# Eight-core graph network: second graph's transposed x in its own buffer, six masked slots on GpSimd, reordered programs

## Chip, cores, metric

One Trainium2 chip, 8 cores. Each core runs the same program on two of the 16 graphs; the cores exchange nothing. The time is device microseconds of the slowest core, and the comparison is between the medians of repeated runs.

## What is computed

`x` is (16, 512, 128), `adj` is (16, 512, 512) of zeros and ones. Four graph layers follow each other, each added to its input and normalised:

```python
x = _layernorm(x + L0(x, adj))   # 8-head attention where adj | adj.T | eye allows, Wo, layernorm, FF 512, layernorm
x = _layernorm(x + L1(x, adj))   # graph attention: softmax over adj of leaky_relu(el_i + er_j), times h = x W
x = _layernorm(x + L2(x, adj))   # four relations r = 1..4: (adj == r) @ x @ weight[r], + bias
x = _layernorm(x + L3(x, adj))   # two rounds of elu(x w_root + b + ((adj == 1).T x / degree) w_rel)
```

## The kernel before

A core holds two graphs, g = 0 and 1, of 512 nodes in four tiles of 128. Each engine has a list of pieces written out by hand (`PE_PROGRAM`, `ACT_PROGRAM`, `DVE_PROGRAM`, `POOL_PROGRAM`, `SP_PROGRAM`), which it works strictly in order; a piece `attn.T.5@0` is piece 5 of step T of graph 0. Semaphores join the engines: a piece that waits holds up all that stands behind it on its engine. The second graph's work is woven into the first one's.

In the attention TensorE forms 32 score tiles per graph, two to a piece (S, line 637). VectorE adds the mask `barred` to each and takes row maxima (line 1130). The maxima are turned (M, line 644), negated by ScalarE into `shift`, and the scores are formed again transposed with the shift added (T, lines 660 and 664). Eight slots of four heads each stand for a group of heads and a tile of keys; a slot is two T pieces. The exponents come from ScalarE (line 929) into `probs`, four buffers used in turn by the slots. Forbidden pairs are dropped in one of two ways. Slots listed in `MASKED[g]` are multiplied with the 0/1 tile `allowed` on GpSimd after the exponent (line 1404). For the others TensorE adds `barred` with two identity matmuls for each T piece (line 670). The weighted sums (V, line 685) follow, and ScalarE may overwrite a `probs` buffer when the V of four slots earlier is done. Score tiles use five PSUM banks in turn.

Loads: `codes` hold adj and its transpose (GpSimd's queue, line 1354 for graph 0 in four tiles, line 1351 for graph 1 in one). The transposed x, `x_turned`, is one buffer for both graphs: graph 0's comes early on ScalarE's queue, and graph 1's on SyncE's queue (line 534) after graph 0's three projections (lines 582, 586, 559) have read it. SyncE then issues the bias rows, the large part of the weights, and x of both graphs. Graph 1's codes wait for eight score tiles. The weights are first read by the fold (`prep.fold`, lines 573 to 575). The pieces of the first and second layer are called `mid`, those of the last two `late`; VectorE makes the relation masks (line 1253, `rel_mask`) and the mask of ones (line 1261, `is_one`).

Of the kernel before, what the change touches and what calls it, by code (L numbers as in the profile page):

```python
# [58 lines left out]
MASKED = ((0, 2, 4, 6), (0, 2, 4, 6))  # L59
# [9 lines left out]
def order(text):  # L69
# [42 lines left out]
    attn.T.0@1 attn.C.1@0 attn.T.1@1 attn.T.2@1 attn.T.3@1 attn.T.4@1 attn.T.5@1 mid.back.0@0 attn.T.6@1 attn.T.7@1
    mid.back.1@0 mid.rstd.0@0 attn.T.8@1 attn.T.9@1 attn.T.10@1 mid.z.0@0 attn.T.11@1 mid.rstd.1@0 attn.T.12@1
    mid.ff1.0@0 mid.z.1@0 mid.ff1.1@0 mid.ff1.2@0 attn.T.13@1 mid.ff1.3@0 attn.M.1@1 mid.rstd.2@0 attn.T.14@1
    mid.rstd.3@0 attn.T.15@1 attn.T.16@1 attn.T.17@1 mid.rstd.4@0 attn.T.18@1 attn.T.19@1 mid.rstd.5@0 mid.y1.0@0
    attn.T.20@1 attn.T.21@1 attn.T.22@1 mid.y1.1@0 attn.T.23@1 attn.T.24@1 attn.T.25@1 attn.T.26@1 mid.score.0@0
    attn.T.27@1 attn.T.28@1 attn.C.0@1 attn.T.29@1 mid.score.1@0 mid.h.0@0 attn.T.30@1 attn.T.31@1 mid.score.2@0
    mid.gat_exp.0@0 mid.score.3@0 mid.gat_exp.1@0 mid.h.1@0 mid.gat_turn.0@0 mid.gat_exp.2@0 mid.gat_turn.1@0
    mid.gat_exp.3@0 mid.gat_turn.2@0 attn.C.1@1 mid.gat_turn.3@0 mid.rstd.6@0 mid.back.0@1 mid.high.0@0 mid.back.1@1
    mid.rstd.7@0 mid.rstd.0@1 mid.high.1@0 mid.z.0@1 mid.rstd.1@1 mid.ff1.0@1 mid.ff1.1@1 mid.z.1@1 late.agg.0@0  # L120
    late.agg.1@0 mid.ff1.2@1 mid.rstd.2@1 mid.ff1.3@1 late.degree.0@0 mid.rstd.3@1 mid.rstd.4@1 late.agg.2@0
    late.agg.3@0 late.degree.0@1 mid.rstd.5@1 mid.y1.0@1 late.rstd.0@0 late.rstd.1@0 mid.y1.1@1 late.high.1@0
    late.y3.0@0 late.high.0@0 mid.score.0@1 mid.score.1@1 mid.score.2@1 mid.score.3@1 mid.h.0@1 late.near.0@0
    mid.gat_exp.0@1 mid.h.1@1 mid.gat_exp.1@1 late.near.1@0 mid.gat_turn.0@1 late.elu.0@0 mid.gat_turn.1@1
    mid.gat_exp.2@1 late.part1.0@0 late.elu.1@0 mid.gat_exp.3@1 mid.gat_turn.2@1 late.part1.1@0 mid.gat_turn.3@1
    late.part2.0@0 mid.rstd.6@1 late.part2.1@0 late.h1.0@0 mid.high.0@1 late.near.2@0 mid.rstd.7@1 late.near.3@0
    mid.high.1@1 late.agg.0@1 late.elu.2@0 late.agg.1@1 late.elu.3@0 late.agg.2@1 late.agg.3@1 late.rstd.2@0
# [49 lines left out]
def build(nc, x, xT, adj, weights, vec_rows, vec_cols, out):  # L177
    with ExitStack() as ctx:
# [343 lines left out]
        def _(sp):  # L522
# [971 lines left out]
```

## Time and profile before

| | |
|---|---|
| median of 3 runs | 195.45 us (194.37 to 213.6) |
| profiled execution | 194.94 us |
| its span, slowest core | 193.1 us (cores 187.7 to 193.1) |
| busy on that core | TensorE 165.7 us (86%), VectorE 142.6 (74%), ScalarE 114.2 (59%), GpSimd 65.4 (34%) |
| data moved | 5.99 MB in 2464 packets |

The span runs from the first to the last instruction of a core. Matmuls are pipelined, so a busy TensorE is not one at its peak. A row of the timeline gives the start in microseconds from the span's start, the duration, engine, line, operation, the tile written and the tile read, with equal neighbours merged (x2 is two instructions), and in brackets how long the engine stood idle before and what released it. Lines are those of the kernel before.

### The profile page before, as it was taken

How to read it: one execution, taken by the hardware profiler on the slowest of the kernel's cores; microseconds unless marked ns; L12 is line 12 of the kernel's file. 1: busy time of each engine (PE TensorE's matmuls, PEld its weight loads, DVE VectorE, ACT ScalarE, POOL GpSimd, SP SyncE). 2: the span in 40 equal slices, each digit the busy share in tenths (PEclk: the TensorE clock that was granted, in tenths of full speed). 3: DMA queues.
4: the chain of work that ended last, by engine and by line, in shares of the span. 5: the costliest groups of instructions: out<-in, count | busy, mean ns of one | idle time of the engine just before them, and what ended most of it. 6: DMA issues, size and time to landing. Idle time of an engine off the chain costs nothing.

```text
span 193.1 us, 3133 instructions; the slowest of 8 cores (187.7 to 193.1 us)
## 1 busy us (share of the span) xinstructions
PE 165.7 (86%) x1012; PEld 101.3 (52%) x1012; DVE 142.6 (74%) x461; ACT 114.2 (59%) x269; POOL 65.4 (34%) x80
## 2 busy tenths in 40 slices
PE   7878409799999999999989998899869999997750
PEld 2225102454634436468243495587648996566550
DVE  4369904886989788894959959957897697675765
ACT  2281002787557557774879975478776973625732
POOL 5695000276267987375359000650000002000000
PEclk9996555999999999999999999999975999999996
DMA  6880999200000000000000000000000000010001
GB/s 124 68 138 0 153 233 300 79 0 0 0 3 2 3 0 0 3 0 0 0 3 2 0 2 3 0 0 0 3 2 0 0 3 0 0 54 2 3 0 54
DMA packets 2464, 5.99 MB, mean 31 GB/s; under 512 B 400, under 2 KB 912, under 8 KB 2192
## 3 DMA queue, kind: packets, MB, share of 16 engines
q0 software_dynamic: 720, 2.10, 8.1%
q1 hardware_dynamic: 1584, 3.43, 5.8%
q10 hardware_dynamic: 144, 0.26, 0.4%
q8 instruction: 8, 0.13, 0.3%
q14 instruction: 8, 0.07, 0.2%
HBM read 7.36 MB, written 0.52 MB: 41 GB/s over the span
## 4 chain that ended last, share of the span: by engine, by line
PE 61%; DVE 16%; DMA 11%; issue 5%; ACT 5%; DVEq 0%; POOLq 0%; ACTq 0%
PE C_bank L685 7%; DMA x_turned<-xT 5%; PE A_pair L736 4%; DMA codes<-adj 3%; DVE state L1157 3%; DMA wts<-weights 3%; PE ring L802 3%; PE ring L637 3%; PE ring L660 3%; PE B_bank L660 2%; DVE stats L1141 2%; PE B_bank L559 2%; PE A_pair L727 2%; PE C_bank L810 2%; PE B_bank L810 2%
## 5 line engine op out<-in xcount | busy, mean ns | idle before, releaser
L1404 POOL TENSOR_TENSOR probs<-probs,allowed 128x512 f32<-128x512 f32 x32 | 37.1, 1189 | 35.6 <-ACT probs L929 35.6
L1130 DVE CUSTOM_DVE_ANT_0 ring<-ring,barred 128x512 f32<-128x512 f32 x44 | 29.8, 715 | 2.3 <-PE B_bank L637 0.9
L929 ACT ACTIVATE probs<-ring 128x512 f32<-128x512 f32 x36 | 20.4, 603 | 9.6 <-PE ring L670 5.0
L929 ACT ACTIVATE probs<-B_bank 128x512 f32<-128x512 f32 x28 | 16.0, 596 | 3.0 <-PE B_bank L670 2.3
L1130 DVE CUSTOM_DVE_ANT_0 B_bank<-B_bank,barred 128x512 f32<-128x512 f32 x20 | 13.8, 708 | 4.7 <-PE B_bank L637 2.6
L637 PE MATMUL ring<-k_pack,q_pack 64*128 64x512 f32 x44 | 15.2, 502 | 2.2 <-DVE maxima L1130 1.4
L685 PE MATMUL C_bank<-probs,values 128*32 128x512 f32 x128 | 16.2, 601 | 0.0
L1157 DVE TENSOR_SCALAR state<-state,moments,rstd 128x128 f32<-128x128 f32 x40 | 13.6, 385 | 2.5 <-ACT rstd L1030 2.1
L1429 POOL TENSOR_TENSOR skip<-state,rows 128x512 f32<-128x512 f32 x2 | 3.0, 1492 | 33.8 <-DVE state L1157 33.8
L1027 ACT ACTIVATE log_var<-moments,eps_tile 128x2 f32<-128x2 f32 x24 | 7.1, 294 | 11.1 <-DVE moments L1146 11.0
L660 PE MATMUL ring<-q_pack,k_pack 64*128 64x512 f32 x36 | 12.2, 454 | 0.5 <-ACT probs L929 0.2
L637 PEld LDWEIGHTS ring<-k_pack,q_pack 64*128 64x128 f32 x44 | 6.2, 196 | 10.7 <-issue 4.9
L1141 DVE BATCH_NORM_STATS2 stats<-state 128x6 f32<-128x128 f32 x48 | 11.3, 281 | 0.4
L1422 POOL TENSOR_TENSOR skip<-state,rows 128x256 f32<-128x256 f32 x4 | 4.0, 1008 | 21.5 <-DVE state L1157 21.5
L906 ACT ACTIVATE q_hi<-A_pair,cols 128x512 fp32r<-128x512 f32 x2 | 1.4, 688 | 16.3 <-PE A_pair L582 16.3
L660 PE MATMUL B_bank<-q_pack,k_pack 64*128 64x512 f32 x28 | 10.9, 459 | 0.0
L664 PE MATMUL ring<-shift,hot 64*128 64x512 f32 x36 | 10.6, 391 | 0.0
L582 PE MATMUL A_pair<-x_turned,wts 128*128 128x512 f32 x4 | 3.2, 886 | 7.3 <-DMA x_turned<-xT 7.3
L664 PE MATMUL B_bank<-shift,hot 64*128 64x512 f32 x28 | 9.4, 403 | 0.0
L1130 DVE DVE_READ_ACCUMULATOR2_ANT maxima<- 128x1 f32 x64 | 8.9, 140 | 0.0
L637 PE MATMUL B_bank<-k_pack,q_pack 64*128 64x512 f32 x20 | 8.3, 522 | 0.4 <-ACT probs L929 0.4
L1114 DVE SCALAR_TENSOR_TENSOR q_lo<-A_pair,cols,q_hi 128x512 fp32r<-128x512 f32 x2 | 1.5, 751 | 9.2 <-ACT q_hi L906 9.2
(287 smaller groups left out, 445.1 us busy)
## 6 DMA issues: line engine op xcount, KB each, us to landing
wts<-weights SPq DMA_DIRECT2D x1, 1216.0 KB, 13.4
codes<-adj POOLq DMA_DIRECT2D x4, 256.0 KB, 6.6
codes<-adj POOLq DMA_DIRECT2D x1, 1024.0 KB, 10.6
rows<-vec_rows SPq DMA_DIRECT2D x1, 576.0 KB, 10.9
x_b<-x SPq DMA_DIRECT2D x2, 256.0 KB, 13.6
out<-state SPq DMA_DIRECT2D x4, 128.0 KB, 1.7
wts<-weights SPq DMA_DIRECT2D x1, 272.0 KB, 5.3
x_turned<-xT ACTq DMA_DIRECT2D x1, 256.0 KB, 5.5
```

What stands on the lines that cost most here:

```text
L637: nc.tensor.matmul(bank_of(g, "S", i), pair_of(q_packs, g, h)[:, t * P:(t + 1) * P], pair_of(k_packs, g, h), start=True, stop=True, tile_p ...
L660: nc.tensor.matmul(bank, pair_of(k_packs, g, h)[:, kt * P:(kt + 1) * P], pair_of(q_packs, g, h), start=True, stop=False, tile_position=pla ...
L664: last = nc.tensor.matmul(bank, hot[at, half, :], shift[g][grp][at, :], start=False, stop=on_pool, tile_position=place_of(h))
L685: last = nc.tensor.matmul(C_bank[j * SLOT:(j + 1) * SLOT, :], values[g][:, kt, grp * GROUP + j, :], probs[n % 4][:, j, :], start=(kt == 0) ...
L736: last = nc.tensor.matmul(A[h][:, i * P:(i + 1) * P], big_a[g][:, f, t * P:(t + 1) * P], w("ff2", f * P, (f + 1) * P), start=(f == 0 and i ...
L810: last = nc.tensor.matmul(nat(Y)[:, t, :], agg_T[g][n][:, t * P:(t + 1) * P], w("rel", (RELATION[n] - 1) * P, RELATION[n] * P), start=(n = ...
L929: nc.scalar.activation(probs[slot % 4][:, j, :], bank_of(g, "T", n), ACT.Exp, scale=SCALE).then_inc(exped, 1)
L1027: nc.scalar.activation(third(log_var[g][:, ts(h)]), moments[g][:, ts(h), 1:2], ACT.Ln, bias=eps_tile[:, :]).then_inc(log_ready[role], 1)
L1130: nc.vector.tensor_tensor_reduce(out=bank, in0=bank, in1=barred[g][:, t, :], scale=1.0, scalar=-3e38, op0=ALU.add, op1=ALU.max, accum_out= ...
L1141: last = nc.vector.bn_stats(stats[g][:, t, :], state[g][:, t, :])
L1157: last = nc.vector.tensor_scalar(rows_t, rows_t, moments[g][:, t, 0:1], rstd[g][:, t:t + 1], ALU.subtract, ALU.mult)
L1404: nc.gpsimd.tensor_tensor(probs[n % 4][:, j, :], probs[n % 4][:, j, :], allowed[:, n % TILES, :], ALU.mult).then_inc(masked, 1)
```

## The change

- `x_T` is two buffers: `x_turned` for graph 0 and `turned[1]`, which graph 1 uses only later, for graph 1. Its load on SyncE's queue waits for the first tile of graph 0's codes instead of for graph 0's v projection. Each buffer has its semaphore, and the fold's wait for both v projections goes.
- Graph 1's codes wait for that transfer instead of for eight score tiles. On SyncE the rows, the weights and, behind them, x wait for graph 1's codes.
- GpSimd masks slots 0, 1, 2, 4, 5, 6 of graph 0 in place of 0, 2, 4, 6. Graph 1 keeps four.
- All five programs are reordered; the pieces are the same but for GpSimd's two new ones. Graph 0's x piece on GpSimd moves behind its last mask. On VectorE graph 0's `barred` steps are taken tile by tile between the evictions, its `allowed` comes ahead of graph 1's projections, and several `rel_mask` and `is_one` pieces come earlier. On TensorE graph 0's v projection moves back by two score pieces.

```diff
-MASKED = ((0, 2, 4, 6), (0, 2, 4, 6))
+MASKED = ((0, 1, 2, 4, 5, 6), (0, 2, 4, 6))
...
 PE_PROGRAM = order("""
-    attn.S.0@0 attn.S.1@0 attn.S.2@0 attn.S.3@0 next.proj.2@0 attn.S.4@0 attn.S.5@0 attn.S.6@0 next.proj.0@1
-    attn.S.7@0 next.proj.1@1 attn.S.8@0 attn.M.0@0 next.spread.0@1 attn.T.0@0 attn.T.1@0 attn.S.9@0 attn.S.10@0
...
+    attn.S.0@0 attn.S.1@0 attn.S.2@0 attn.S.3@0 attn.S.4@0 attn.S.5@0 next.proj.2@0 attn.S.6@0 next.proj.0@1
+    attn.S.7@0 next.proj.1@1 attn.M.0@0 attn.S.8@0 attn.T.0@0 next.spread.0@1 attn.S.9@0 attn.T.1@0 attn.S.10@0
...
 DVE_PROGRAM = order("""
-    next.bmax.0@0 next.blt.0@0 next.bmax.1@0 next.blt.1@0 next.bdiag.0@0 next.bdiag.1@0 attn.S.0@0 attn.S.1@0
...
+    next.bmax.0@0 next.blt.0@0 next.bdiag.0@0 attn.S.0@0 attn.S.1@0 next.bmax.1@0 next.blt.1@0 attn.S.2@0
+    next.bdiag.1@0 attn.S.3@0 attn.S.4@0 attn.S.5@0 next.bmax.2@0 attn.S.6@0 next.blt.2@0 attn.S.7@0 next.bdiag.2@0
+    attn.S.8@0 next.bmax.3@0 attn.S.9@0 next.blt.3@0 attn.S.10@0 next.bdiag.3@0 attn.S.11@0 attn.S.12@0 attn.S.13@0
+    attn.S.14@0 attn.S.15@0 next.allowed.0@0 next.proj.0@1 next.proj.1@1 attn.S.16@0 attn.S.17@0 attn.S.18@0
...
+    attn.S.31@1 late.is_one.0@0 late.rel_mask.1@0 mid.resid.2@0 mid.stats.2@0 mid.moments.2@0 mid.resid.3@0
...
+    late.is_one.0@1 mid.leaky.2@0 mid.gat_inv.0@0 late.rel_mask.0@1 mid.gat_top.1@0 mid.leaky.3@0 late.rel_mask.1@1
+    mid.resid.6@0 mid.stats.6@0 mid.gat_inv.1@0 mid.moments.6@0 late.rel_mask.2@1 late.rel_mask.3@1 mid.apply.6@0
...
 POOL_PROGRAM = order("""
-    next.adj.0@1 attn.mask.0@0 attn.mask.2@0 attn.mask.4@0 mid.x.0@0 attn.mask.6@0 mid.x.0@1 attn.mask.0@1 mid.x1.0@0
-    mid.x1.1@0 attn.mask.2@1 attn.mask.4@1 attn.mask.6@1 mid.x1.0@1 mid.y2.0@0 mid.x1.1@1 mid.y2.0@1
+    next.adj.0@1 attn.mask.0@0 attn.mask.1@0 attn.mask.2@0 attn.mask.4@0 attn.mask.5@0 attn.mask.6@0 mid.x.0@0
+    attn.mask.0@1 mid.x.0@1 mid.x1.0@0 mid.x1.1@0 attn.mask.2@1 attn.mask.4@1 attn.mask.6@1 mid.x1.0@1 mid.y2.0@0
+    mid.x1.1@1 mid.y2.0@1
...
+        x_T = [x_turned, turned[1]]
...
                 if what == "xT":
-                    sp.wait_ge(v_proj, g)
-                    sp.dma_start(x_turned[:, :], xT[g]).then_inc(xT_loaded, 16)
+                    sp.wait_ge(codes_in[0][0], 16)
+                    sp.dma_start(x_T[g][:, :], xT[g]).then_inc(xT_loaded[g], 16)
                 if what == "weights":
+                    sp.wait_ge(codes_in[1][0], 16)
...
                 pe.wait_ge(pack_in, 4 * PAIRS)
-                pe.wait_ge(v_proj, GRAPHS)
...
-                    pe.wait_ge(xT_loaded, g * 16 + 16)
+                    pe.wait_ge(xT_loaded[g], 16)
...
                 if g:
-                    pool.wait_ge(scored, 8)
+                    pool.wait_ge(xT_loaded[1], 16)
```

## Rows read from the trace of the kernel before

**Rows 1.** The page: its first line, and the granted TensorE clock in 40 slices (tenths).

```profile
span 193.1 us, 3133 instructions; the slowest of 8 cores (187.7 to 193.1 us)
...
PEclk9996555999999999999999999999975999999996
```

**Rows 2.** Stretch (us): its length; busy PE, PEld, DVE, ACT, POOL (count); clock; DMA.

```profile
36.00:72.00 36.00, 35.06 (x222) 16.11 (x218) 29.50 (x81) 24.70 (x49) 24.67 (x22) 1.00 0.01 2
```

**Rows 3.** Timeline: start, us, engine, line, tile; brackets: idle before, releaser.

```profile
19.00 0.33 SPq L534 DMA_DIRECT2D x_turned<-xT  x1
...
28.68 2.08 PE L582 MATMUL A_pair<-x_turned,wts 128*128 128x512 f32 x2 [6.94 <-DMA x_turned<-xT]
...
34.34 0.63 PE L644 MATMUL B_bank<-wts,maxima 128*66 128x128 f32 x4 [0.49 <-DVE maxima L1130]
...
35.68 0.47 PE L660 MATMUL B_bank<-q_pack,k_pack 64*128 64x512 f32 x1
```

**Rows 4.** Timeline: the opening, and two evictions beside GpSimd's first mask (rows 6).

```profile
10.27 0.42 DVE L1080 TENSOR_TENSOR barred<-codes 128x512 bf16<-128x512 bf16 x1 [0.41 <-DMA codes<-adj]
...
11.85 0.49 PE L637 MATMUL ring<-k_pack,q_pack 64*128 64x512 f32 x2 [0.20 <-ACT k_pack L911]
...
15.98 0.44 DVE L1080 TENSOR_TENSOR barred<-codes 128x512 bf16<-128x512 bf16 x1
...
16.96 0.28 DVE L1084 TENSOR_SCALAR barred<-barred 128x512 bf16<-128x512 bf16 x1
...
17.77 0.21 DVE L1089 TENSOR_TENSOR barred<-barred,not_self 128x128 bf16<-128x128 bf16 x1
...
20.95 0.79 PE L637 MATMUL B_bank<-k_pack,q_pack 64*128 64x512 f32 x1
...
38.81 0.73 DVE L1130 CUSTOM_DVE_ANT_0 ring<-ring,barred 128x512 f32<-128x512 f32 x1
...
39.46 0.73 DVE L1130 CUSTOM_DVE_ANT_0 ring<-ring,barred 128x512 f32<-128x512 f32 x1
```

**Rows 5.** DMA issues: line, queue, count, KB, us to landing.

```profile
wts<-weights SPq DMA_DIRECT2D x1, 1216.0 KB, 13.4
...
codes<-adj POOLq DMA_DIRECT2D x1, 1024.0 KB, 10.6
...
x_turned<-xT SPq DMA_DIRECT2D x1, 256.0 KB, 9.6
```

**Rows 6.** Timeline: GpSimd's masks and a pair of identity matmuls.

```profile
37.60 4.52 POOL L1404 TENSOR_TENSOR probs<-probs,allowed 128x512 f32<-128x512 f32 x4 [19.76 <-ACT probs L929]
...
48.64 0.60 PE L670 MATMUL ring<-barred,ident 128*128 128x512 bf16 x2
...
49.18 0.50 PE L660 MATMUL ring<-q_pack,k_pack 64*128 64x512 f32 x1
...
54.63 4.53 POOL L1404 TENSOR_TENSOR probs<-probs,allowed 128x512 f32<-128x512 f32 x4 [5.09 <-ACT probs L929]
...
63.38 4.51 POOL L1404 TENSOR_TENSOR probs<-probs,allowed 128x512 f32<-128x512 f32 x4
```

**Rows 7.** Timeline: the allow mask on VectorE, and GpSimd beside it.

```profile
36.16 0.69 DVE L1108 TENSOR_SCALAR allowed<-barred 128x2048 bf16<-128x2048 bf16 x1
...
67.85 1.27 POOL L1413 TENSOR_TENSOR skip<-x_b,rows 128x512 f32<-128x512 f32 x1
...
68.05 1.62 DVE L1108 TENSOR_SCALAR allowed<-barred 128x2048 bf16<-128x2048 bf16 x1
```

**Rows 8.** Timeline: the fold of the weights on TensorE.

```profile
52.20 0.49 PE L573 MATMUL A_pair<-wts,big_a 128*128 128x128 f32 x2
```

**Rows 9.** Timeline: VectorE ahead of the second residual of graph 0.

```profile
88.81 0.42 DVE L1184 TENSOR_TENSOR state<-A_pair,skip 128x256 f32<-128x256 f32 x1 [1.60 <-PE A_pair L736]
```

**Rows 10.** The chain that ended last, in order of time: start, us, what.

```profile
122.59 0.69 DVE is_rel L1253
...
123.28 0.96 DVE probs L1253
```

More of the change, by code:

```diff
@@ L112 @@
[L112 to L126, printed above, removed]
@@ new lines @@
+    attn.S.19@0 attn.S.20@0 attn.S.21@0 attn.S.22@0 attn.S.23@0 attn.S.24@0 attn.S.25@0 attn.S.26@0 attn.S.27@0
+    attn.S.28@0 attn.S.29@0 attn.S.30@0 attn.S.31@0 next.barred.0@1 next.barred.1@1 next.barred.2@1 attn.S.0@1
+    attn.S.1@1 attn.S.2@1 attn.S.3@1 prep.fold.0@0 attn.S.4@1 attn.S.5@1 attn.S.6@1 attn.S.7@1 attn.S.8@1 attn.S.9@1
+    attn.S.10@1 attn.S.11@1 attn.S.12@1 attn.S.13@1 attn.S.14@1 attn.S.15@1 attn.S.16@1 attn.S.17@1 late.rel_mask.0@0
+    attn.S.18@1 attn.S.19@1 next.allowed.0@1 attn.S.20@1 mid.ctx.0@0 attn.S.21@1 mid.ctx.1@0 attn.S.22@1 attn.S.23@1
@@ new lines @@
+    late.rel_mask.2@0 mid.apply.1@1 late.rel_mask.3@0 mid.resid.2@1 mid.stats.2@1 mid.moments.2@1 mid.apply.2@1
+    mid.resid.4@1 mid.stats.4@1 mid.moments.4@1 mid.resid.3@1 mid.stats.3@1 mid.moments.3@1 late.degree.0@0
+    mid.apply.3@1 mid.resid.5@1 mid.stats.5@1 mid.moments.5@1 mid.apply.4@1 mid.el.0@1 mid.apply.5@1 late.resid.1@0
+    late.resid.0@0 late.stats.1@0 late.stats.0@0 late.moments.1@0 late.moments.0@0 late.degree.0@1 mid.el.1@1
+    late.apply.0@0 late.apply.1@0 late.low.0@0 mid.gat_max.0@1 mid.gat_max.1@1 mid.gat_max.2@1 mid.gat_max.3@1
@@ new lines @@
+    mid.leaky.0@1 mid.gat_top.0@1 late.low.1@0 mid.leaky.1@1 mid.gat_top.1@1 late.root.0@0 late.pre.1@0 mid.leaky.2@1
+    late.pre.0@0 mid.gat_inv.0@1 late.elu.1@0 late.elu.0@0 mid.leaky.3@1 mid.resid.6@1 late.rest.1@0 mid.stats.6@1
+    late.rest.0@0 mid.moments.6@1 mid.gat_inv.1@1 late.part3.0@0 late.part3.1@0 mid.apply.6@1 mid.resid.7@1
+    mid.stats.7@1 mid.moments.7@1 mid.low.0@1 mid.apply.7@1 late.root.1@0 late.pre.2@0 late.pre.3@0 mid.low.1@1
+    late.elu.2@0 late.elu.3@0 late.resid.2@0 late.stats.2@0 late.moments.2@0 late.resid.3@0 late.stats.3@0
@@ L166 @@
+    late.apply.2@0 late.moments.3@0 late.apply.3@0 late.resid.0@1 late.stats.0@1 late.resid.1@1 late.moments.0@1
+    late.stats.1@1 late.moments.1@1 late.apply.0@1 late.apply.1@1 late.low.0@1 late.low.1@1 late.root.0@1 late.pre.0@1
+    late.pre.1@1 late.elu.0@1 late.elu.1@1 late.rest.0@1 late.rest.1@1 late.part3.0@1 late.part3.1@1 late.root.1@1
+    late.pre.2@1 late.pre.3@1 late.elu.2@1 late.resid.2@1 late.elu.3@1 late.stats.2@1 late.resid.3@1 late.moments.2@1
     late.stats.3@1 late.moments.3@1 late.apply.2@1 late.apply.3@1
@@ L325, in build @@
         x_loaded = [sem(f"x_loaded{g}") for g in range(GRAPHS)]
-        xT_loaded = sem("xT_loaded")
+        xT_loaded = [sem(f"xT_loaded{g}") for g in range(GRAPHS)]
         pads_zeroed = sem("pads_zeroed")
```

130 lines of the change are left out of this document (60 added, 70 removed).

## The prediction

> **What bounds the kernel now.** I read the page first: the span is 193.1 us on the slowest core, and the line of granted clocks (40 slices of 4.83 us) shows full speed almost everywhere, with one long hole in slices 4 to 7, about 16 to 34 us, and a short one near 142 us [rows 1]. The table by stretches says how tight the rest is: from 36 to 72 us TensorE is busy 35.06 of 36 us, VectorE 29.50 [rows 2]. So after the hole TensorE sets the pace and a microsecond taken from it, or from a wait in front of it, is worth up to a microsecond; VectorE has 6.5 us of air there.
>
> The timeline around the hole names its cause [rows 3]. SyncE issues the second graph's transposed x at 19.00 us, because it waits until graph 0's v projection has read the only buffer. The first q projection of graph 1 starts at 28.68 us, after 6.94 us in which TensorE stood behind that transfer. The engines work in order, so everything queues up: VectorE's next piece in its order is the low part of that projection, and the score tiles of graph 0 behind it wait though their own data are there. This is a stall of the whole core, with no work to hide it. The first exponent tile of the attention (T.0, line 660) starts at 35.68 us, 1.34 us after the turned maxima (line 644, 34.34 us).
>
> **Part 1: the early load.** The transfer gets its own buffer and waits only for the first tile of codes, which VectorE uses from 10.27 us [rows 4]. Issued there (0.33 us, [rows 3]), and landing as slowly as now (9.6 us, [rows 5]), it arrives at 20.2 us. Who reads it? By the new order TensorE does S.0 to S.5, the v projection, S.6, and then the q projection of graph 1. VectorE paces this: with barred, scored and masked tile by tile, its first eviction can start when the first score is out, at 11.85 + 0.49 = 12.34 us [rows 4]. Evictions follow each other every 0.65 us (38.81 to 39.46, beside a GpSimd mask), and the mask work of a tile costs 0.44 + 0.28 + 0.21 = 0.93 us [rows 4]. S.5 needs the banks of seven evictions and one tile's mask work: 12.34 + 7 x 0.65 + 0.93 = 17.8 us. Then come S.5 (0.79 us at the low clock, the row at 20.95, [rows 4]), the v projection and S.6 (2.08 us, the price that a projection has at the low clock in [rows 3], and 0.79): the q projection is reached at about 21.5 us. The transfer is there 1.3 us earlier even at its present slowness. The stall goes.
>
> What is late next? VectorE ends the 16th eviction at 12.34 + 16 x 0.65 + 3 x 0.93 = 25.5 us, if TensorE keeps up. TensorE needs from 21.5 us two projections and one more score pair: 2 x 2.08 + 0.79 = 4.95 us at the low clock, to 26.5 us; at the full clock half of it, so that VectorE decides. With 1.34 us from the turned maxima to T.0, T.0 starts between 26.9 and 27.9 us: 7.8 to 8.8 us earlier than now. I take 8.3, the middle, because the clock was still at half speed in the slice behind 28.68 us, while TensorE worked there, and at full speed in the next [rows 1]: the projections here may run at either level. **Minus 8.3 us, bounds 7.8 and 8.8.**
>
> The codes of graph 1 now wait for that transfer and the weights, rows and x for the codes. Nobody is queued behind GpSimd's wait before the first mask; SyncE has only these loads. At present prices: transfer at 20.2, codes 10.6 us later at 30.8, the large weights 13.4 us after that at 44.2, plus their issue [rows 5]. The fold of the weights stands on TensorE at 52.20 us [rows 8], less 8.3 and 0.7 (below) 43.2 us. That is 1 us short, but the present prices come from a crowd (transfer, codes, rows, weights and x together); one behind another they should be shorter. I cost it at nothing; its cover is those transfers' own shrinking, and if they don't shrink it costs 1 us and a little issue time.
>
> **Part 2: two more slots on GpSimd.** A slot that GpSimd masks needs no identity matmuls. Two of these take 0.54 us of TensorE (48.64 to 49.18, [rows 6]); slots 1 and 5 have four such pairs, so 2.2 us, less the small overlap with their neighbours: I take 2.0 us. GpSimd pays 4.52 us a slot. It starts 1.92 us after T.0 (37.60 against 35.68, [rows 6, 3]), so at 29.3 us; slots 0, 1 and 2 end at 42.9. Slot 4 comes to it at 54.63 - 8.3 - 1.0 = 45.3 us; slots 4, 5 and 6 end at 58.9. Now slot 6 ends at 63.38 + 4.51 = 67.9 us; 8.3 and 2.0 us earlier would be 57.6. GpSimd is 1.3 us too slow for the whole gain, and its last slot is awaited by the weighted sum V.6 on TensorE and by the next graph's allow mask on VectorE. **Minus 2.0 plus 1.3: minus 0.7 us, bounds minus 2.0 and nothing.**
>
> VectorE also meets GpSimd more often. Its allow mask took 0.69 us with GpSimd idle and 1.62 us when it began 0.20 us into a GpSimd instruction [rows 7]: 0.93 us more. The three barred steps of graph 1, six instructions, now fall next to slot 2's masks. At 0.93 us each that is 5.6 us at the worst, inside the 6.5 us of VectorE's air [rows 2], so I cost it at nothing and make the rest a rival. The Trainium skill, page "SBUF — State Buffer", section "SBUF: two separate sides", says that VectorE and GpSimd share one pair of ports under an exclusive lock: whoever starts first holds it for a whole instruction and the other is fully blocked. By that rule the trace agrees (the mask ended 0.55 us after the GpSimd instruction did), and it speaks against moving work from TensorE to GpSimd where VectorE is short: with each of the six blocked for a whole mask instruction (4.52 / 4 = 1.13 us) VectorE would need 6.8 us, 0.3 more than its air, and the sum would be 0.3 us higher.
>
> **Part 3: the orders.** The same pieces in another order, no instruction more; most moves swap neighbours, and I price the ones that move far. Relation masks (line 1253) move on VectorE. The chain of work that ended last spends 0.69 and 0.96 us in two of them, one after the other, from 122.59 us [rows 10]. The second moves to an earlier place, and so does one that followed them; two others (a relation mask and the 1-mask of graph 0) go to where VectorE now sits idle 1.60 us, before the residual at 88.81 us [rows 9], at 0.69 us each by the allow mask's price [rows 7]. Against that, two masks of graph 1 now stand between the moments and the apply of graph 0's last middle normalisation, at 2 x 0.69 = 1.4 us if nothing there was waiting anyway. At best the 0.96 us is saved and the short half-speed hole near 142 us does not open either: its two slices of 4.83 us at 0.7 and 0.5 [rows 1] are some 6 to 7 us at half speed, which give back 3 us. Bounds: 4.0 us gained, 1.5 lost. I take **minus 0.5 us**: half of the 0.96 us, with the hole where it is, since the pieces around it (the last relation product, the turns of graph 1's second layer) keep their order.
>
> **Sum.** The profiled execution took 194.94 us with a span of 193.1: 194.94 - 8.3 - 0.7 - 0.5 = **185.4 us**. It lies 0.51 us below the median of the three runs, 195.45. The terms' bounds give 194.94 - 8.8 - 2.0 - 4.0 = 180.1 and 194.94 - 7.8 + 1.5 = 188.6.
>
> **Rivals.**
> - *GpSimd and VectorE take over the attention stage.* For it: GpSimd's 1.3 us of lateness, and the stretched allow mask [rows 7]. Against it: the evictions, which fill most of VectorE's time here, keep a step of 0.65 us beside a GpSimd mask [rows 4]. If the six barred instructions cost 0.93 us each and half of it shows (2.8 us), and the masks bring nothing: 194.94 - 8.3 + 2.8 - 0.5 = 188.9 us. This is what the Trainium skill's lock rule of "SBUF — State Buffer" leads to.
> - *The early load does not remove the stall.* The transfer is now issued among graph 0's codes. For it: TensorE waits for whatever lands after 21.5 us, one for one. Against it: even 9.6 us of landing leaves 1.3 us. If it takes 14 us it lands at 24.6 us, 3.1 us late: 188.5 us; the gain is gone altogether from a landing at about 30 us.
> - *Slower: the chain of loads.* Transfer, codes, weights and x, each waiting for the one before, and TensorE in order at the fold. With present prices and issue times the fold waits 1 to 3 us: 186 to 188 us. It ends above before only from a landing of the large weights after 43.2 + 9.5 = 52.7 us, that is 8 us more than at present prices.
>
> **How the numbers follow.** Forecast 0.70 (own range 180.1 to 188.6, mostly 183 to 187), the first rival 0.15, the second 0.08, the third 0.07. About 2% is what a measurement of this kernel can tell from no change: 191.0 us on 194.94. Forecast and first rival lie below it, and most of the second and third: faster 0.91; within 2% 0.06, from the late ends of the second and third; slower 0.03, from the third past its point. The range of 181.5 to 189.0 us leaves out only the corner below where every term is at its best at once, and takes in the rivals' own prices; what lies past 189.0 us is their late ends.
>
> **What would show it.** Right: the q projection of graph 1 near 21.5 us without a wait for a transfer; T.0 at 26.9 to 27.9 us; 24 identity matmuls on line 670 in place of 32; slot 6 of the masks ending near 58.9 us; no wait on line 573. Wrong: a new wait for a transfer on TensorE, at line 582 or 573; VectorE idle for GpSimd, or its barred steps stretched with TensorE idle behind them; a half-speed stretch that reaches into the attention stage.

## The result, and the profile after

The changed kernel takes 186.54 us (median of 4 runs, 185.32 to 186.99), the kernel before 194.91 us in the same comparison: a ratio of 0.957, 95% interval 0.950 to 0.964. The forecast was 185.4 us, inside 181.5 to 189.0. The profiled execution took 185.32 us, with a span of 183.5 us, against 194.94 and 193.1. Medians here and below are over all executions; ratios leave out those in a slow state (the cores of one die behind the other's at a lower granted clock, or the whole over 1.5% above the fastest), such as the 213.6 us of the kernel before.

The page of the changed kernel: its granted clock, which answers to [rows 1], and the DMA issues (KB each, us to landing), which answer to [rows 5]; the last row is from the full table of DMA issues.

```profile
PEclk9998559999999999999999999999969999999996
...
wts<-weights SPq DMA_DIRECT2D x1, 1216.0 KB, 8.4
...
codes<-adj POOLq DMA_DIRECT2D x1, 1024.0 KB, 9.4
...
turned<-xT SPq DMA_DIRECT2D x1, 256.0 KB, 6.5
```

The hole of four slices in the opening has become two, with a light one ahead of them. The load of graph 1's transposed x lands in 6.5 us instead of 9.6. The large weights land in 8.4 us instead of 13.4 and graph 1's codes in 9.4 instead of 10.6; they now go one behind the other. Without the two holding waits (e6_no_chain below) these two take 14.9 and 13.8 us.

The timeline of the changed kernel's slowest core, in order of the engines: the load of graph 1's transposed x on SyncE (9.49) and what waited for it, graph 1's codes on GpSimd; then TensorE in the opening, to the first exponent tile (line 662, T.0), and the first row of the fold's table (its durations in ns, and its starts).

```profile
9.49 0.33 SPq L536 DMA_DIRECT2D turned<-xT  x1
...
16.34 0.58 POOL L1353 DMA_DIRECT2D codes<-adj  x1
...
16.44 0.50 PE L639 MATMUL ring<-k_pack,q_pack 64*128 64x512 f32 x1 [1.63 <-DVE maxima L1132]
...
20.15 2.07 PE L562 MATMUL A_pair<-wts,x_turned 128*128 128x128 f32 x8
...
23.07 2.05 PE L584 MATMUL A_pair<-turned,wts 128*128 128x512 f32 x2
...
28.86 0.50 PE L662 MATMUL B_bank<-q_pack,k_pack 64*128 64x512 f32 x1 [0.31 <-ACT shift L924]
...
L575 PE MATMUL A_pair<-wts,big_a x2: 275/326/377, 47.5 to 47.7; 128*128 128x128 f32 x2
```

The 6.94 us behind the transfer [rows 3] are gone: GpSimd issues graph 1's codes, which wait for that transfer, at 16.34 us right behind its own work, and the load had landed by then (9.49 + 6.5 = 16.0). The q projection starts at 23.07 without a wait. The fold at 47.5 waits for no weights. What is late instead on this core is VectorE, once, for 1.63 us: a mask piece beside a GpSimd memset (13.66 to 15.57) took 1.15 us where the same piece took 0.28 before [rows 4]. On three of the eight cores (0, 3 and 4) it took 0.29 to 0.37 us, and TensorE has no wait of that size there.

```profile
14.58 1.15 DVE L1086 TENSOR_SCALAR barred<-barred 128x512 bf16<-128x512 bf16 x1
```

The attention stage of the changed kernel: GpSimd's masks, a wait of TensorE for one of them, the barred steps of graph 1 beside them, and the stretch of 36 to 72 us that answers to [rows 2].

```profile
30.38 14.47 POOL L1406 TENSOR_TENSOR probs<-probs,allowed 128x512 f32<-128x512 f32 x12 [13.47 <-ACT probs L931]
46.02 13.52 POOL L1406 TENSOR_TENSOR probs<-probs,allowed 128x512 f32<-128x512 f32 x12 [1.17 <-ACT probs L931]
...
39.44 1.07 PE L687 MATMUL C_bank<-probs,values 128*32 128x512 f32 x8 [0.69 <-POOL probs L1406]
...
42.39 1.44 DVE L1094 TENSOR_TENSOR barred<-codes 128x2048 bf16<-128x2048 bf16 x1
43.87 1.53 DVE L1098 TENSOR_SCALAR barred<-barred 128x2048 bf16<-128x2048 bf16 x1
...
36.00:72.00 36.00, 35.12 (x234) 16.99 (x230) 31.83 (x91) 25.65 (x52) 33.54 (x30) 1.00 0.01 2
```

GpSimd is now busy 33.54 of these 36 us (24.67 before), VectorE 31.83 (29.50). Slot 6 ends at 46.02 + 13.52 = 59.54 us, and TensorE does not wait for it. It waits 0.68 to 0.70 us for slot 1 instead, on every core (V.1, the row at 39.44).

The barred steps of graph 1 differ from core to core. The first rows below are two of these steps in the kernel before, the others the same two on core 3 of the changed kernel, with TensorE's next wait:

```profile
49.70 1.22 DVE L1092 TENSOR_TENSOR barred<-codes 128x2048 bf16<-128x2048 bf16 x1
...
51.68 0.63 DVE L1102 TENSOR_TENSOR barred<-barred,not_self 128x128 bf16<-128x128 bf16 x4
```

```profile
40.76 2.57 DVE L1094 TENSOR_TENSOR barred<-codes 128x2048 bf16<-128x2048 bf16 x1
...
44.09 1.60 DVE L1104 TENSOR_TENSOR barred<-barred,not_self 128x128 bf16<-128x128 bf16 x4
...
46.72 0.50 PE L639 MATMUL ring<-k_pack,q_pack 64*128 64x512 f32 x1 [0.93 <-DVE maxima L1132]
```

On cores 3, 4 and 7 they are stretched this way, and TensorE waits 0.92 to 0.93 us behind them; on the other five it does not.

**Where the time went.** The time of each of the 8 cores falls into three stages: to T.0, from there to graph 0's first turned context (line 706), and the rest, to the end of its span. Before, four cores had T.0 near 32.4 us and four near 36.0; the late four set the time, and their load took 9.6 to 10.1 us to land, that of the others 7.3 to 7.6. On the mean of the late four: T.0 36.0, then 36.6, then 119.6 us. After, on the mean of all eight: 27.7, 35.3, 119.9. So the opening gives 8.3 us, the attention stage 1.3, and the rest takes back 0.4; together 9.2 of the 9.6 us between the two profiled executions. The attention stage after takes 34.8 us on the five cores without the wait behind the barred steps and 36.1 on the three with it.

### The profile page after: what moved, and what is told of

Read it like the earlier page. It is cut to its first block and busy times, and to the rows that moved or that the text cites. A ratio compares the mean times of both kernels' runs of the same rounds, so it can differ in the third digit from the quotient of the medians.

```text
span 183.5 us, 3126 instructions; the slowest of 8 cores (182.4 to 183.5 us)
## 1 busy us (share of the span) xinstructions
PE 161.8 (88%) x1004; PEld 99.5 (54%) x1004; DVE 144.1 (79%) x461; ACT 115.0 (63%) x269; POOL 74.9 (41%) x88
## 5 line engine op out<-in xcount | busy, mean ns | idle before, releaser
L1406 POOL TENSOR_TENSOR probs<-probs,allowed 128x512 f32<-128x512 f32 x40 | 47.2, 1214 | 21.6 <-ACT probs L931 21.0
L1132 DVE CUSTOM_DVE_ANT_0 ring<-ring,barred 128x512 f32<-128x512 f32 x42 | 28.7, 713 | 3.6 <-PE ring L639 3.3
L1132 DVE CUSTOM_DVE_ANT_0 B_bank<-B_bank,barred 128x512 f32<-128x512 f32 x22 | 15.2, 711 | 3.3 <-PE ring L639 1.7
L931 ACT ACTIVATE probs<-B_bank 128x512 f32<-128x512 f32 x27 | 15.5, 602 | 3.4 <-PE B_bank L672 1.8
L666 PE MATMUL ring<-shift,hot 64*128 64x512 f32 x37 | 10.6, 394 | 0.0
L662 PE MATMUL B_bank<-q_pack,k_pack 64*128 64x512 f32 x27 | 9.8, 468 | 0.5 <-ACT shift L924 0.3
L639 PE MATMUL B_bank<-k_pack,q_pack 64*128 64x512 f32 x22 | 9.7, 530 | 0.2 <-DVE maxima L1132 0.2
L666 PE MATMUL B_bank<-shift,hot 64*128 64x512 f32 x27 | 8.3, 390 | 0.0
L662 PEld LDWEIGHTS ring<-q_pack,k_pack 64*128 64x128 f32 x37 | 5.2, 184 | 5.3 <-issue 3.0
L1148 DVE BATCH_NORM_AGGREGATE moments<-stats 128x2 f32<-128x6 f32 x48 | 5.9, 163 | 2.1
L639 PEld LDWEIGHTS B_bank<-k_pack,q_pack 64*128 64x128 f32 x22 | 3.8, 201 | 6.7 <-DVE maxima L1132 3.7
```

The costliest lines, as they stand in the source:

```text
L639: nc.tensor.matmul(bank_of(g, "S", i), pair_of(q_packs, g, h)[:, t * P:(t + 1) * P], pair_of(k_packs, g, h), start=True, stop=True, tile_p ...
L662: nc.tensor.matmul(bank, pair_of(k_packs, g, h)[:, kt * P:(kt + 1) * P], pair_of(q_packs, g, h), start=True, stop=False, tile_position=pla ...
L666: last = nc.tensor.matmul(bank, hot[at, half, :], shift[g][grp][at, :], start=False, stop=on_pool, tile_position=place_of(h))
L931: nc.scalar.activation(probs[slot % 4][:, j, :], bank_of(g, "T", n), ACT.Exp, scale=SCALE).then_inc(exped, 1)
L1132: nc.vector.tensor_tensor_reduce(out=bank, in0=bank, in1=barred[g][:, t, :], scale=1.0, scalar=-3e38, op0=ALU.add, op1=ALU.max, accum_out= ...
L1406: nc.gpsimd.tensor_tensor(probs[n % 4][:, j, :], probs[n % 4][:, j, :], allowed[:, n % TILES, :], ALU.mult).then_inc(masked, 1)
```

## The experiments

All the parts of the change meet in this table. "Held" means that graph 1's codes wait for the load, and the rows, weights and x for the codes. T.0 and the stage behind it are means over the 8 cores of one profiled execution each, in us; ratios to the kernel before on the same chip, with their 95% intervals.

| run | load | transfers behind it held | masks | orders | T.0 | T.0 to turned context | median | ratio |
|---|---|---|---|---|---|---|---|---|
| before | late | no | 4 | old | 34.2 | 36.5 | 194.91 | 1 |
| after | early | yes | 6 | new | 27.7 | 35.3 | 186.54 | 0.957 (0.950 to 0.964) |
| e1_load | early | yes | 4 | old | 27.9 | 36.5 | 187.56 | 0.957 (0.953 to 0.961) |
| e2_masks | late | no | 6 | old | 34.3 | 40.9 | 200.42 | 1.025 (1.021 to 1.029) |
| e3_four_masks | early | yes | 4 | new | 28.2 | 36.0 | 187.60 | 0.957 (0.951 to 0.962) |
| e4_old_orders | early | yes | 6 | old | 28.2 | 41.6 | 193.72 | 0.990 (0.986 to 0.993) |
| e10_two_moved | early | yes | 6 | old, two pieces moved | 27.7 | 36.8 | 189.17 | 0.968 (0.964 to 0.973) |
| e14_put_back | early | yes | 6 | new, two put back | 27.4 | 38.5 | 191.37 | 0.975 (0.968 to 0.983) |
| e7_late_load | late | yes | 6 | new | 27.6 | 35.5 | 186.83 | 0.958 (0.955 to 0.961) |
| e12_late_no_chain | late | no | 6 | new | 33.2 | 35.1 | 191.97 | 0.982 (0.979 to 0.985) |
| e6_no_chain | early | no | 6 | new | 27.3 | 35.5 | 185.76 | 0.952 (0.947 to 0.957) |
| e13_chain_alone | late | yes | 4 | old | 28.3 | 36.6 | 189.09 | 0.968 (0.963 to 0.973) |

### The parts, one at a time

e1_load is the change with the orders and `MASKED` of before. e2_masks has its `MASKED` and GpSimd's list alone. e3_four_masks is the change without the two new slots. e4_old_orders has load and six masks, and every list but GpSimd's as before.

```diff
 # e1_load, e3_four_masks (against the changed kernel)
-MASKED = ((0, 1, 2, 4, 5, 6), (0, 2, 4, 6))
+MASKED = ((0, 2, 4, 6), (0, 2, 4, 6))
 # e1_load, e4_old_orders: PE_, ACT_, DVE_, SP_PROGRAM as before the change
```

> The early load alone: x_T in two buffers, the new waits of the transfer, the codes and the weights; four masked slots and all orders as before. Theory (the load carries the gain): no wait for a transfer at the q projection of graph 1; T.0, now at 36.0 us in the mean of the four slow cores before and 27.7 us in the mean of all cores after, comes at 28 to 29 us, since VectorE ends S.12 at 23.6 us as before and then needs the q projection's 2.1 us, 0.7 us of ScalarE and three evictions; from T.0 to the first turn of the context 36.6 us as before; time 187 to 188.5 us. Rival (the opening orders are needed for the gain): T.0 at 30.5 us or later, time 190 us or more.

> Six masked slots of graph 0 alone, with GpSimd's list as after; loads and the other orders as before. Theory: T.0 stays at 36 us; T.0 to the first turn of the context shortens from 36.6 us by 0.5 to 1.7 us, as it did after (34.8 us on five cores, 36.1 on three); time 193.2 to 194.4 us against 194.9. Rival (GpSimd and VectorE take over the attention stage): that stretch does not shorten or grows, the barred steps of graph 1 take 1.5 us each, time 195 us or more.

> The kernel after with four masked slots of graph 0 again, its orders kept. Theory (the masks give 0.7 to 1.7 us net): T.0 as after, the stretch to the first turn 36.0 to 36.8 us instead of 34.8 to 36.1; time 187.2 to 188.3 us against 186.5 after. Rival (what the masks give in this stretch is given back behind it): time 186.2 to 186.8 us.

> The early load and the six masks in the orders of before (only GpSimd's list is that of after). Theory (the orders are worth about nothing): time within 1 us of after, 186 to 187.5 us. Rival of the prediction's third part (the orders give 0.5 us or more): the difference to after is 1 to 3 us, time 187.5 to 189.5 us; then the parts show where: T.0, the stretch to the first turn, or behind it.

Measured: e1_load 0.957, e2_masks 1.025, e3_four_masks 0.957, e4_old_orders 0.990. The first and third came as expected. e2_masks missed its theory and fits its rival (195 us or more), though not for the rival's reason, as follows below. e4_old_orders missed both its theory and its rival, which ended at 189.5 us. The load alone gives as much as the whole change. The two more masks alone make the kernel slower by 2.5%, and on top of the load they take back most of its gain. The new orders with four masks give nothing that can be measured (0.957 with either orders). So the parts don't add: in the old orders the two masks cost 0.990 - 0.957 = 0.033, some 6 us; in the new ones they cost nothing. What the reordering is worth is that. One row of the table limits this: e12_late_no_chain has six masks and the new orders without the benefit of the load, and lies at 0.982, 1.8% under the kernel before, with T.0 1.0 us earlier and the stage behind it 1.4 us shorter. With the load in place (after against e1_load) the stage is 1.2 us shorter too, but the rest behind it 0.6 us longer, and the ratio shows no gain; why the rest is longer no run tells.

Most of the 6 us is in the table's second stage, 41.6 us against 36.5. Two pieces of VectorE in the kernel before, and then the timeline of e4_old_orders: VectorE, TensorE, and the stretches of 2 us (columns as in [rows 2]).

```profile
58.78 0.92 DVE L1253 TENSOR_SCALAR is_rel<-codes 128x2048 f16<-128x2048 bf16 x1
59.62 0.28 DVE L1319 TENSOR_SCALAR rows<-rows 128x256 f32<-128x256 f32 x1
```

```profile
52.66 1.56 DVE L1255 TENSOR_SCALAR is_rel<-codes 128x2048 f16<-128x2048 bf16 x1
54.15 1.24 DVE L1321 TENSOR_SCALAR rows<-rows 128x256 f32<-128x256 f32 x1
...
56.31 0.50 PE L639 MATMUL ring<-k_pack,q_pack 64*128 64x512 f32 x1 [1.57 <-DVE maxima L1132]
...
54.00:56.00 2.00, 0.73 (x4) 0.21 (x2) 2.00 (x4) 1.26 (x3) 2.00 (x2) 1.00 0.00 0
56.00:58.00 2.00, 1.54 (x7) 0.85 (x7) 2.00 (x7) 0.28 (x1) 2.00 (x3) 0.96 0.00 0
58.00:60.00 2.00, 1.64 (x6) 0.75 (x6) 1.51 (x6) 0.80 (x2) 2.00 (x3) 0.50 0.00 0
60.00:62.00 2.00, 2.00 (x7) 0.49 (x10) 0.54 (x1) 1.57 (x3) 2.00 (x3) 0.50 0.00 0
62.00:64.00 2.00, 2.00 (x12) 0.83 (x6) 0.87 (x4) 0.00 (x0) 1.84 (x3) 0.50 0.00 0
```

Between two evictions VectorE has the first relation mask and the rows of the folded weights. Beside GpSimd's masks they take 1.56 and 1.24 us, where before they took 0.92 and 0.28, GpSimd being at the end of a slot (54.63 + 4.53 = 59.16 us, [rows 6]). The score banks are not emptied, TensorE waits 1.57 us, and is busy 0.73 of 2 us. Then its granted clock falls from 1.00 to 0.50, and it works at 1.2 GHz for over 6 us in a stage where it sets the pace. In the three stretches from 58 to 64 us it is busy 5.64 us at half the clock, 2.8 us lost, so here the clock costs more than the wait.

### Two pieces of VectorE's list

That reading makes two forecasts: take these two pieces away from there, in the old orders, and the loss goes; put them back there, in the new orders, and it comes.

```diff
 # e10_two_moved (DVE_PROGRAM of before)
-    attn.S.7@1 late.rel_mask.0@0 prep.fold.0@0 attn.S.8@1
+    attn.S.7@1 attn.S.8@1
-    attn.S.17@1 next.allowed.0@1
+    attn.S.17@1 late.rel_mask.0@0 prep.fold.0@0 next.allowed.0@1
 # e14_put_back (DVE_PROGRAM of after)
-    attn.S.3@1 prep.fold.0@0 attn.S.4@1 attn.S.5@1 attn.S.6@1 attn.S.7@1 attn.S.8@1
+    attn.S.3@1 attn.S.4@1 attn.S.5@1 attn.S.6@1 attn.S.7@1 late.rel_mask.0@0 prep.fold.0@0 attn.S.8@1
-    attn.S.17@1 late.rel_mask.0@0 attn.S.18@1
+    attn.S.17@1 attn.S.18@1
```

> The early load and six masks in the orders of before, which gave 193.72 us, with two pieces of VectorE's list set later: the first relation mask and the rows of the folded weights stand behind the eviction of the 18th half score tile of the second graph instead of behind the 8th. Theory (the six masks cost what they do because these two pieces run beside GpSimd's masks at 1.56 and 1.24 us and make TensorE wait, and its clock then falls to half): most of the 6 us comes back, 188 to 190 us, ratio 0.958 to 0.970. Rival (the masks cost by the order of TensorE's own list, or because GpSimd's last slot is late): 192 to 195, ratio 0.983 to 0.997.

> The changed kernel with two pieces of VectorE's list put back where they were before the change: the rows of the folded weights and the first relation mask stand behind the eviction of the 8th half score tile of the second graph. Theory (these two pieces beside GpSimd's masks are what the six masks cost): 2 to 5 us over the changed kernel, ratio 0.968 to 0.985. Rival (they cost only together with the old order of TensorE's list): within 0.8 us, 0.953 to 0.962.

Measured: e10_two_moved 189.17 us, ratio 0.968, the attention stage 36.8 us instead of 41.6. e14_put_back 191.37 us, ratio 0.975, the stage 38.5 us instead of 35.3. Both went with the theory. In the stage nearly the whole loss goes with the two pieces (36.8 us against 36.5 in e1_load), in the time two thirds of it. First VectorE's pieces in e10_two_moved, where GpSimd's masks end at 60.84 us:

```profile
60.32 1.07 DVE L1255 TENSOR_SCALAR is_rel<-codes 128x2048 f16<-128x2048 bf16 x1
61.31 0.28 DVE L1321 TENSOR_SCALAR rows<-rows 128x256 f32<-128x256 f32 x1
```

Then the same two pieces and the stretches in e14_put_back:

```profile
52.64 1.22 DVE L1255 TENSOR_SCALAR is_rel<-codes 128x2048 f16<-128x2048 bf16 x1
53.78 1.24 DVE L1321 TENSOR_SCALAR rows<-rows 128x256 f32<-128x256 f32 x1
...
55.93 0.79 PE L639 MATMUL B_bank<-k_pack,q_pack 64*128 64x512 f32 x1 [2.04 <-DVE maxima L1132]
...
54.00:56.00 2.00, 0.07 (x1) 0.07 (x1) 2.00 (x5) 0.69 (x2) 2.00 (x3) 0.61 0.00 0
56.00:58.00 2.00, 2.00 (x9) 0.42 (x9) 1.82 (x6) 0.00 (x0) 2.00 (x3) 0.50 0.00 0
58.00:60.00 2.00, 2.00 (x10) 0.83 (x6) 0.50 (x1) 0.00 (x0) 1.92 (x4) 0.50 0.00 0
60.00:62.00 2.00, 2.00 (x10) 0.57 (x12) 1.07 (x5) 1.09 (x2) 1.92 (x2) 0.68 0.00 0
```

The price can be added up on this core, where the stage takes 40.7 us against 36.1 on the same core of the changed kernel, 4.6 us more. TensorE idles 1.93 us of 54 to 56, and in the next three stretches it loses 2 x (0.50 + 0.50 + 0.32) = 2.6 us to the clock: 4.6 us. This is the costliest core. TensorE waits 1.53 to 2.06 us at this place on all eight; on cores 1 and 5 its clock stays at 1.00 and the stage takes 36.6 us, 1.8 more than on the same cores of the changed kernel, and on the six where it falls 38.0 to 40.7. So the wait alone costs 1.8 us on these two, and a slower clock follows it on some cores only. Where two small pieces stand on another engine decides whether the two masks cost this stage 5 us or nothing. e10_two_moved is still above e1_load, which has four masks: in the old orders the masks don't pay even then. In the profiled executions 0.2 us of that lies in the stage and 0.9 behind it; whether the masks or the pieces' new place cost the 0.9 no run separates.

### Early, or alone

The prediction took the load's 9.6 us [rows 5] for a slow transfer and its early issue for the cure. Four runs tell the time of issue from the crowd, the other transfers under way beside it. In e7_late_load the load is issued at about 19 us, as before the change; the transfers behind it are held.

```diff
 # e7_late_load (changed kernel)
-                    sp.wait_ge(codes_in[0][0], 16)
+                    sp.wait_ge(scored, 12)
 # e12_late_no_chain: that, and codes, rows, weights, x issued as before
-                    sp.wait_ge(codes_in[1][0], 16)
-                    pool.wait_ge(xT_loaded[1], 16)
+                    pool.wait_ge(scored, 8)
 # e6_no_chain: early load, both waits taken out
 # e13_chain_alone (kernel before, its one buffer, its late load)
+                    sp.wait_ge(codes_in[1][0], 16)
-                    pool.wait_ge(scored, 8)
+                    pool.wait_ge(xT_loaded, 32)
```

> The changed kernel with the load of the second graph's transposed x held back until six score tiles are done, so that it should land at 25 to 27 us instead of before 16.4. Theory (TensorE wants it at 23.1, and what it lands later than that is paid in full): TensorE waits 2 to 4 us ahead of the projections, the first transposes at 30 to 32 instead of 27.7, 189 to 191 us, ratio 0.968 to 0.980. Rival (VectorE's evictions behind it hide the wait): within 0.8 us of the changed kernel, 0.957 to 0.961.

> The kernel before with its one buffer, its orders and its four masks, and its load of the second graph's transposed x issued where it was (about 17 to 19 us); only the transfers behind it are held back: the codes wait for it, the rows and weights for the codes. Theory (what made the load late is the crowd: with 2.6 us from issue to landing where nothing runs beside it, as in the run with the late load, against 7 to 10 us before): it lands at 20 to 22 us, TensorE waits under 1 us for it, ratio 0.955 to 0.965, the whole gain without the early load. Rival (the early issue is what counts): 0.985 to 1.000, and 1.01 or more if the codes and weights then come late.

> The changed kernel with the load held back to six score tiles (issued at about 19 us) and nothing held behind it: codes, rows, weights and x are issued as they were before the change. Theory (the crowd): landing 7 to 10 us after issue, at 26 to 29 us, TensorE waits 4 to 7 us, 191 to 195 us, ratio 0.975 to 1.000. Rival (a buffer of its own and the new orders are enough): within 1 us of the run with the late load and the chain, 0.955 to 0.963.

> The changed kernel with its early load, and nothing held behind it: codes, rows, weights and x are issued as soon as their engines come to them. Theory (early or alone, one of the two is enough): the load has over 13 us to land before TensorE wants it at 23.1, so even at 10 us it is hidden; within 0.8 us of the changed kernel, ratio 0.953 to 0.962. Rival (the chain is needed in any case): TensorE waits 1 us or more for it, 0.963 or more.

e7_late_load went against my theory: 186.83 us, nothing lost. Its timeline shows why, and it isn't VectorE that hides a wait: the load, alone, was there in 2.6 us (19.08 to 21.69, where GpSimd's wait for it ends), and the q projection ran at 21.89 without a wait.

```profile
19.08 0.33 SPq L536 DMA_DIRECT2D turned<-xT  x1
...
21.69 0.58 POOL L1353 DMA_DIRECT2D codes<-adj  x1 [6.76 <-DMA turned<-xT]
...
21.89 2.05 PE L584 MATMUL A_pair<-turned,wts 128*128 128x512 f32 x2
```

In e12_late_no_chain the codes are issued at 18.19 us ahead of it and the rows, weights and x right behind it. The load, issued at 20.90, then holds TensorE until 29.29, 8.4 us. Below, the two rows of the timeline, and the DMA queues (packets, MB, share of 16 engines) from 18.2 to 25 us and from 25 to 29.24, where it lands; by their bytes q0 is GpSimd's queue with the codes and q1 SyncE's:

```profile
20.90 0.33 SPq L536 DMA_DIRECT2D turned<-xT  x1
...
29.29 2.07 PE L583 MATMUL A_pair<-turned,wts 128*128 128x512 f32 x2 [5.69 <-DMA turned<-xT]
...
q0 software_dynamic: 88, 0.72, 69.1%
...
q1 hardware_dynamic: 235, 0.68, 58.2%
```

Up to 25 us only the codes move. Then SyncE's queue moves 0.68 MB before the load is there, and the load is only 0.26 of it. So the load stood behind the codes first and then shared its own queue with what was issued after it. Which of the two holding waits does more was not run.

And e13_chain_alone, two waits in the kernel before, has it in 2.9 us (19.65 to 22.50) and T.0 at 28.3 us, without a buffer of its own:

```profile
19.65 0.33 SPq L534 DMA_DIRECT2D x_turned<-xT  x1
...
22.50 0.58 POOL L1352 DMA_DIRECT2D codes<-adj  x1 [5.94 <-DMA x_turned<-xT]
```

e6_no_chain, early and in the crowd, loses nothing either (0.952). There the load takes 5.5 to 9.6 us, but it is issued at 7 to 10 us and TensorE wants it at 21 at the earliest. So early or alone, one is enough, and with neither the wait of 4 to 7 us is back on every core. The separate buffer is needed only for early. e13_chain_alone at 0.968 lies about 1% over e1_load. In the profiled executions T.0 is 0.3 us later and the rest behind the turned context 0.8 us longer: that rest takes 118.8 to 118.9 us on cores where the clock holds near 135 us and 119.5 to 120.9 where it falls, and it falls on five cores of e13_chain_alone and on three of e1_load. Why it falls on more of them stays open.

### The opening and the later orders

e5_old_tail has the new orders only up to the last feed-forward matmul of graph 0 and the old ones behind. e8_warm adds 11 matmuls that nothing reads to the opening, where TensorE waited and ran at half clock.

```diff
 # e8_warm, PE_PROGRAM
-    attn.S.2@0 attn.S.3@0 attn.S.4@0 attn.S.5@0
+    attn.S.2@0 prep.warm.5@0 attn.S.3@0 prep.warm.3@0 attn.S.4@0 prep.warm.3@0 attn.S.5@0
```

> The changed kernel with its own orders up to the end of the first graph's feed-forward layer on TensorE, and the orders of before behind that. Theory (the later orders are no gain; the trace of the changed kernel has 1.1 us more on undisturbed cores from the aggregation to the last relation matmul, 52.23 against 51.11): 0.5 to 1 us under the changed kernel, a ratio to the kernel before of 0.950 to 0.955. Rival (the later orders fit the new start and are worth something): 0.5 to 2 us over it, 0.960 to 0.968. Third: no difference, 0.957.

> The changed kernel with 11 matmuls more whose results nothing reads, 5, 3 and 3 of them behind the third, fourth and fifth score matmul of the first graph, where TensorE waited 1.63 us and then ran at half clock from about 16.4 to 28. Theory (the opening is set by TensorE at the lower of its two clocks): the clock stays at 2.4 GHz, the transposes of the first graph start about 1 us earlier (26.7 on the mean instead of 27.7), ratio 0.950 to 0.954. Rival (VectorE's 16 evictions set the opening): no gain, or 0.3 us lost to the added matmuls, 0.957 to 0.960.

e5_old_tail: 187.35 us, 0.958 (0.953 to 0.963), no difference; the theory that the later orders cost something fell. e8_warm: 185.80 us, 0.954 (0.950 to 0.958), an interval that overlaps the changed kernel's. Its opening did as expected: the clock holds from 13 to 24 us on its slowest core (0.61 and 0.50 in the changed kernel from 16 to 24), and T.0 is at 26.2 us on the mean, 1.5 us earlier. What is late next is VectorE: TensorE now waits 1.79 us for its maxima ahead of the turned ones (line 646). And the attention stage is 0.6 and the rest 0.8 us longer than in the changed kernel, so that nearly all of it is given back. The traces show where. In the attention stage TensorE waits 0.92 to 0.93 us behind the barred steps of graph 1 on five cores (three in the changed kernel), and on five its clock falls behind the wait of 1.79 us. In the rest the clock falls near 90 us on six cores (two in the changed kernel); these take 120.8 to 121.1 us, the other two 119.9. Why the clock falls near 90 on more cores stays open; no run was made for it.

Two stretches of e8_warm (columns as in [rows 2]) and that wait:

```profile
16.00:20.00 4.00, 3.94 (x17) 2.21 (x17) 3.78 (x15) 0.60 (x1) 0.00 (x0) 1.00 0.89 154
20.00:24.00 4.00, 2.38 (x6) 0.66 (x4) 4.00 (x15) 1.38 (x2) 0.00 (x0) 1.00 0.54 111
...
24.17 0.63 PE L646 MATMUL ring<-wts,maxima 128*66 128x128 f32 x4 [1.79 <-DVE maxima L1135]
```

## Why the prediction came out, step by step

**Part 1, minus 8.3.** The size held: 36.0 to 27.7 us on the cores that set the time. Its inner steps were off by up to 1.6 us. The q projection came at 23.07 instead of 21.5 on the slowest core, since VectorE's mask piece, costed at 0.28, took 1.15 and TensorE waited 1.63 us; on the three cores where it took 0.29 to 0.37 the q projection came at 21.0 to 21.8 us. T.0 was between 26.6 and 29.1 us, outside 26.9 to 27.9 on five cores of eight. That VectorE decides at the full clock e8_warm bears out: TensorE waits for its maxima there, and T.0 comes at 26.2 on the mean, 0.7 us before the 26.9 forecast. The step that failed is the cause, which the prediction had only by half: "because it waits until graph 0's v projection has read the only buffer" named the late issue, and the price of 9.6 us was carried along as the load's own. That price was the crowd's: 2.6 to 2.9 us alone, and holding back the transfers behind it gives most of the gain without the early issue. The chain that I priced as a risk is thus a second cure in itself. Its cover, that transfers "one behind another should be shorter", is what the rows show (weights 13.4 to 8.4 us). The fold waited for nothing, with 13 us to spare on the slowest core: the weights, issued at 26.09, had landed at 34.5 us, the fold came at 47.5 and not at 43.2.

**Part 2, minus 0.7.** With the new orders the stage from T.0 is 0.7 us shorter with six masks than with four (35.3 against 36.0, one execution each); in the time the two can't be told apart (0.957 both). The identity matmuls are 24 as forecast (line 672). GpSimd's last slot ended at 59.54 against 58.9 expected. But the 1.3 us of its lateness did not show there: V.6 waits for nothing, and V.1 waits 0.7 us. The step that failed is "so I cost it at nothing" for VectorE's stretched pieces. The barred steps themselves cost TensorE 0.93 us on three cores, one of the signs of being wrong that the prediction named; on these three the masks bring nothing (36.1 against 36.0), on the other five 1.1 us. And counting only the six barred instructions against 6.5 us of air missed two other pieces, between evictions, whose stretch TensorE cannot pass. In the old orders that is 5 us of the stage. Air in a stretch as a whole says little on a place where the next engine waits for each piece.

The Trainium skill, page "SBUF — State Buffer", section "SBUF: two separate sides", states that VectorE (in some of its instructions) and GpSimd lock each other out of shared ports for a whole instruction. By that rule the trace agrees in sign and size: 1.56 and 1.24 us where GpSimd masks, 1.07 and 0.28 where its masks are about done, and the 0.96 us added to the 0.28 is below one mask instruction (4.52 / 4 = 1.13 us, [rows 6]). The first rival, priced at plus 2.8 us, put it on the six barred instructions. Where VectorE did hold up the stage, in e4_old_orders and e14_put_back, it was by the two other pieces and cost 3.2 to 5 us of the stage; the rival left out the fall of TensorE's clock behind the wait.

**Part 3, minus 0.5.** This term failed. "The same pieces in another order, no instruction more; most moves swap neighbours" looked at the late relation masks, and there nothing is to be measured (e5_old_tail). The move that mattered most is a relation mask and the fold's rows, from the 8th half tile to other places, and I priced it at nothing. Given six masks, the orders are worth 0.990 - 0.957, 6 us; given four, nothing.

**The sum** of 185.4 against 186.54 us came out because Part 1 is nearly all of it, and because the two mistakes behind it cancel: what the masks cost in the old orders, which Part 2 put at nothing, the moves that Part 3 did not price take away. Added part by part to the kernel before, the masks would have been plus 5 us (e2_masks). That they cancel was in the kernel but not in the working, so this half of the number is luck. The second rival (the load doesn't remove the stall) and the third (the chain, to 52.7 us) were refuted by the missing waits.

## What to carry to other kernels

When a transfer is late, ask what is under way beside it before moving it: two waits that hold back transfers nobody needs yet did nearly what a new buffer and an earlier issue did. When work moves to GpSimd, look on VectorE for the pieces that stand between two evictions beside it, and move those out of the way first; the edit and the reordering are one change and are to be priced together. A wait on TensorE is to be priced with the slow clock that may follow it, here between nothing and more than the wait itself.

## What was not expected of the hardware

On the slowest cores a load of 256 KB took 2.6 to 2.9 us from issue to use with nothing beside it and 8.4 to 9.6 us among 1024 KB of codes ahead and 1792 KB of rows and weights behind. Being issued ahead of the rows and weights did not protect it: SyncE's queue had moved 0.68 MB when it landed (e12_late_no_chain). A wait of 1.57 us on TensorE in an otherwise full stage was followed by 6 us at 1.2 GHz (e4_old_orders); behind one of 1.53 us the clock held at 1.00 on two cores of e14_put_back and fell on three. A VectorE piece of 0.28 us can take 1.24 us beside GpSimd's masks, while the evictions beside them keep their 0.65 us step.
